# Thirteen weight loads of the first attention, issued with batch 6 instead of batch 1

## The chip, the cores and the metric

The kernel runs on one core of a Trainium2 chip. The metric is the device time of one execution in microseconds (us); lower is better. The core has five engines that run their own instruction streams and meet at semaphores: TensorE (PE, with PEld for its weight loads), VectorE (DVE), ScalarE (ACT), GpSimd (POOL) and SyncE (SP). SP computes nothing here; it issues transfers. POOL issues transfers too, on a queue of its own.

## The reference

Two blocks of gated cross-attention, each followed by a mixture of experts, on `x` of 8 batches x 256 rows x 256 columns:

```python
x = x + tanh(g_xattn[0]) * L0_xattn(ctx_2048, layernorm(x), b, seq_len)    # 16 heads of 16, the first attention
x = x + tanh(g_ffn[0])   * L0_ffn(layernorm(x), router_w, router_b, expert_w, expert_b)   # top 1 of 8 experts
x = x + tanh(g_xattn[1]) * L1_xattn(ctx_2048, layernorm(x), masks, W_src, W_tgt, W_out, ...)   # 8 heads of 32
x = x + tanh(g_ffn[1])   * L1_ffn(layernorm(x), wg, shared_w1, shared_w2, expert_w1, expert_w2) # top 8 of 64 + shared
```

The first attention uses no weight matrix: the queries are the normalised `x`, the keys and values are the two halves of `ctx_2048`. Its logits get a bias `b` and a mask, then softmax over the 256 keys, then the values.

## The kernel before, in words

The program is a row of blocks, and every engine ends a block before any begins the next: `setup`, `attn0` (the first attention), `ffn0`, `attn1`, `route`, `experts`. Setup ends at 20.9 us and attn0 at 177.4 us of the profiled span; the experts take the second half.

**attn0** walks over the 8 batches, two buffers (slots) deep: batch b uses slot b % 2. For each batch PE, DVE and ACT do this, with the row's line number:

- PE's `max_pass` (L605) multiplies the queries with a narrow (bf16) copy of the keys, `kzb`, for each of 16 heads, and DVE's `maximum` (L426) reduces each result to the maximum of a row. This runs one batch ahead: the passes of batch b + 1 stand between the other work of batch b. The first pass of a batch waits on `kb_loaded[s]`, the narrow keys of its slot.
- PE's `scores` (L619) multiplies queries and full-width keys, `kz`; they come in four groups of four heads, each counted in `sc_ready`. The first group of a batch waits on `kv_loaded[s]`, the nine transfers of its slot. ACT takes the exponentials (`pt`, L528).
- PE's `values` (L633) multiplies them with `vaug`, the values in a padded layout, which POOL copies from the loaded `vraw` (`pad_values`, L388); L591 and L573 turn queries, L650 turns the result.

**Who loads what.** SP's list is `load(b)` for b = 0..7: batches 0 and 1 need the four bias rows of `kz` alone (L148; their keys came in setup). From batch 2 on SP first waits until the scores of batch b - 2 are done (`sc_ready`) and the values of batch b - 2 have been copied (`v_padded`), and then issues four transfers of keys (L140), one of values (L141) and four of biases (L148), nine in all. POOL loads the narrow keys: `narrow(b)` issues four transfers of keys (L155) and four of biases (L160). POOL's order is queries of batch b + 1, `pad_values(b)`, `narrow(b + 1)`; `pad_values(b)` waits for the nine transfers of batch b and for the values of batch b - 2.

`steps` unrolls batches 0 and 1, loops over 2 to 5, and unrolls 6 and 7, so that b is a plain number for 0, 1, 6 and 7 only.

**The weights.** `load_weights` issues thirteen transfers that attn0 itself never reads: the experts of ffn0 (`ew0`), the projections of attn1 (`w_tgt`, `w_src`, `w_out`), the shared expert of the last stage (`shared`), the routers and the bias vectors. They go into `wring` and a few small tiles, which no other instruction of attn0 touches. SP waits for all thirteen (`weights_in`) at the end of its part of attn0, and so does the end of the block. All of SP's transfers go on one queue (q1 in the profile), POOL's on another (q0).

Of the kernel before, what the change touches and what calls it, by code (L numbers as in the profile page):

```python
# [27 lines left out]
B, S, D = 8, 256, 256  # L28
# [49 lines left out]
def steps(eng, n, body, slots=2):  # L78


    for k in range(slots):
        body(k, 0, k)
    with eng.Fori(1, n // slots - 1) as i:
        for k in range(slots):
            body(slots * i + k, i, k)
    for k in range(n - slots, n):
        body(k, n // slots - 1, k % slots)


def clear(eng, spent):  # L90

    for s in spent:
        eng.sem_clear(s)


def apart(eng):

    eng.nop(nofuse=True)  # L98
# [38 lines left out]
def load_keys(sp, g, a, b, s):  # L137

    for j in range(4):
        sp.dma_start(g.kz[32 * j + 2:32 * j + 2 + DH0, s, :, :], head_keys(a, b)[j]).then_inc(g.kv_loaded[s], 16)  # L140
    sp.dma_start(g.vraw[:, s, :, :],  # L141
                 a["ctx"][ds(b, 1), :, D:2 * D].rearrange("o (k p) d -> p (o k) d", p=P)).then_inc(g.kv_loaded[s], 16)


def load_biases(sp, g, b, s):

    for j in range(4):
        sp.dma_start(g.kz[32 * j:32 * j + 2, s, :, :], g.bm_dram[ds(b, 1), :, :, :].rearrange("o r g k -> r (o g) k")  # L148
                     ).then_inc(g.kv_loaded[s], 16)
# [150 lines left out]
def attn0(nc, g, a):  # L300
    G = H0 // 4
    with ExitStack() as ctx:
# [28 lines left out]
        def known(b, below):  # L331
            return isinstance(b, int) and b < below

        @block.sync
        def _(sp):
            def load(b, i, s):
                if known(b, 2):
                    load_biases(sp, g, b, s)
                else:
                    sp.wait_ge(sc_ready, G * (b - 1))  # L340
                    sp.wait_ge(v_padded, b - 1)
                    apart(sp)
                    load_keys(sp, g, a, b, s)
                    load_biases(sp, g, b, s)
                if isinstance(b, int) and b == 1:
                    load_weights()

            def load_weights():

                for dst, name in ((g.ew, "ew0"), (g.w_tgt, "w_tgt"), (g.w_src, "w_src"), (g.w_out, "w_out"), (g.sw, "shared"),  # L350
                                  (g.eb, "eb0"), (g.rw, "router_w"), (g.b_tgt, "b_tgt"),
                                  (g.b_key, "b_key"), (g.b_val, "b_val"), (g.b_out, "b_out"), (g.wg, "wg")):
                    sp.dma_start(dst, a[name]).then_inc(weights_in, 16)
                sp.dma_start(g.rb, a["router_b"].partition_broadcast(P)).then_inc(weights_in, 16)

            steps(sp, B, load)
            clear(sp, spent)
            sp.wait_ge(weights_in, 13 * 16)
# [2207 lines left out]
```

## Time and profile before

| | |
|---|---|
| three runs | 1294.79, 1295.45 and 1297.45 us; median 1295.45 us |
| the profiled execution | 1297.0 us, of which the span is 1294.9 us |
| PE busy, share of the span | 88% |
| DVE, POOL, ACT | 55%, 43%, 41% |
| transfers | 231.98 MB, mean 179 GB/s |
| mean granted clock of TensorE | 0.946 |

The span is the time from the first to the last instruction that the profile shows; the rest of the profiled execution's time, 2.1 us, lies around it. A busy share is an average over stages with different limits, so what matters for this change is read from the stretch of attn0 alone.

### The profile page before, as it was taken

The page shows a single profiled execution, that of the slowest core. Times are in us where ns is not written, and L with a number is a line of the kernel's source. Part 1 is how long each engine was busy: PE and PEld are TensorE (multiplying, and loading weights), DVE is VectorE, ACT ScalarE, POOL GpSimd, SP SyncE. Part 2 cuts the span into 40 slices and gives each one's busy share as a digit, 9 for nine tenths or more (in the row PEclk, how much of TensorE's full clock was granted, in tenths as well). Part 3 has the DMA queues.
Part 4 walks back from the last instruction along what each step waited for, and adds up shares of the span by engine and source line. Part 5 has one row for each costly group of instructions (what it writes and reads, how often), then busy time and mean ns, then how long its engine had stood idle before and what let it go on. Part 6 is the DMA issues. An engine that isn't in the chain of part 4 may idle for free.

```text
span 1294.9 us, 26687 instructions
## 1 busy us (share of the span) xinstructions
PE 1135.3 (88%) x9338; PEld 992.9 (77%) x9338; DVE 713.9 (55%) x1619; ACT 535.7 (41%) x883; POOL 557.1 (43%) x679
## 2 busy tenths in 40 slices
PE   1898976827999959998699999999999999999992
PEld 0455554526777638997699999999999999999991
DVE  4677744454677668988254444454444544444541
ACT  1567631202443426666144334434444444434430
POOL 4344102341433372333312555555455556455544
PEclk9999976959999978999799999999999999999996
DMA  7311131428566433101377888888888878889812
GB/s 204 137 45 44 23 106 53 135 66 198 156 159 159 107 150 105 37 31 33 91 290 257 287 284 294 284 266 286 285 272 300 283 260 295 281 270 304 282 21 25
DMA packets 100228, 231.98 MB, mean 179 GB/s; under 512 B 16353, under 2 KB 70489, under 8 KB 99770
## 3 DMA queue, kind: packets, MB, share of 16 engines
q1 hardware_dynamic: 74410, 197.12, 44.8%
q0 software_dynamic: 21584, 29.91, 10.8%
q10 hardware_dynamic: 4160, 4.00, 1.2%
q8 instruction: 42, 0.69, 0.2%
q14 instruction: 32, 0.26, 0.1%
HBM read 202.86 MB, written 29.23 MB: 179 GB/s over the span
## 4 chain that ended last, share of the span: by engine, by line
PE 48%; DMA 1%; issue 1%; POOL 0%; ACT 0%; DVE 0%; POOLq 0%
PE ps L2391 33%; PE ps L128 10%; PE ps L2411 4%; PE ps L2377 1%; DMA out<-zq,to_b 1%; PE ps L2375 0%; POOL out L2208 0%; POOL out L2211 0%; DVE zq L2289 0%; ACT xt L2322 0%; ACT xt L2324 0%; POOLq L98 0%
## 5 line engine op out<-in xcount | busy, mean ns | idle before, releaser
L2391 PE MATMUL ps<-xt,wring 128*128 128x160 f32 x3072 | 442.2, 301 | 0.7 <-ACT xt L2324 0.7
L2391 PEld LDWEIGHTS ps<-xt,wring 128*128 128x128 f32 x3072 | 423.7, 191 | 7.7 <-issue 6.6
L2258 DVE TENSOR_TENSOR gt<-ps,sil 128x384 f32<-128x384 f32 x128 | 71.0, 555 | 324.9 <-ACT sil L2331 324.9
L2208 POOL DMA_INDIRECT out<-za,to_a x64 | 102.8, 1607 | 205.8 <-DVE zq L2289 95.8
L2331 ACT ACTIVATE sil<-ps 128x480 f32<-128x480 f32 x128 | 73.2, 572 | 260.6 <-PE ps L2391 260.6
L128 PE MATMUL ps<-w_hi,gt_hi 128*128 128x256 f32 x384 | 115.3, 300 | 0.0
L128 PE MATMUL ps<-w_lo,gt_hi 128*128 128x256 f32 x384 | 108.4, 282 | 0.0
L128 PE MATMUL ps<-w_hi,gt_lo 128*128 128x256 f32 x384 | 108.4, 282 | 0.0
L2346 ACT ACTIVATE gt_hi<-gt 128x384 fp32r<-128x384 f32 x128 | 67.0, 524 | 95.7 <-DVE gr L2259 95.7
L426 DVE TENSOR_REDUCE qpad<-ps 128x2 f32<-128x512 f32 x128 | 83.7, 688 | 32.6 <-PE ps L605 32.0
L2211 POOL DMA_INDIRECT out<-zq,to_b x64 | 85.6, 1337 | 19.5 <-issue 19.5
L2175 POOL DMA_INDIRECT xa<-table,rows_a x61 | 64.4, 1056 | 50.7 <-POOL rows_a L2172 39.0
L1188 POOL TENSOR_TENSOR wring<-wring 128x1024 f32<-128x1024 f32 x16 | 37.8, 2360 | 102.2 <-ACT wring L1377 102.2
L528 ACT ACTIVATE pt<-ps,bm 128x1024 f32<-128x1024 f32 x64 | 67.8, 1111 | 33.4 <-PE ps L619 32.7
L1743 POOL TENSOR_TENSOR gt_lo<-wring,gt_hi 128x256 fp32r<-128x256 f32 x48 | 35.6, 748 | 95.5 <-ACT gt_hi L1948 86.9
L128 PEld LDWEIGHTS ps<-w_hi,gt_hi 128*128 128x128 f32 x384 | 73.2, 191 | 0.4 <-issue 0.4
L128 PEld LDWEIGHTS ps<-w_lo,gt_hi 128*128 128x128 f32 x384 | 73.3, 191 | 0.0
L128 PEld LDWEIGHTS ps<-w_hi,gt_lo 128*128 128x128 f32 x384 | 73.3, 191 | 0.0
L2264 DVE TENSOR_TENSOR gt_lo<-gt,gt_hi 128x384 fp32r<-128x384 f32 x128 | 70.6, 551 | 0.6 <-ACT gt_hi L2346 0.6
L128 PE MATMUL ps<-yt_hi,sw_hi 128*128 128x256 f32 x192 | 58.0, 302 | 6.4 <-DVE wring L1847 6.3
L1456 PE MATMUL ps<-ctx_t,wring 128*128 128x256 f32 x128 | 33.4, 411 | 26.5 <-PEq L721 26.5
L2270 DVE TENSOR_TENSOR w_lo<-w2x,w_hi 128x1536 fp32r<-128x1536 f32 x32 | 56.0, 1751 | 0.0
(300 smaller groups left out, 2343.9 us busy)
## 6 DMA issues: line engine op xcount, KB each, us to landing
wring<-in_experts SPq DMA_DIRECT2D x148, 768.0 KB, 5.6
w2x<-in_experts SPq DMA_DIRECT2D x32, 768.0 KB, 7.4
wring<-in_experts SPq DMA_DIRECT2D x16, 576.0 KB, 6.2
ks<-k_dram SPq DMA_DIRECT2D x24, 256.0 KB
qs<-q_dram SPq DMA_DIRECT2D x24, 256.0 KB
k_dram<-kparts SPq DMA_DIRECT2D x8, 512.0 KB, 2.9
q_dram<-qparts SPq DMA_DIRECT2D x8, 512.0 KB, 4.2
ctx_t<-in_ctx_t ACTq DMA_DIRECT2D x6, 512.0 KB, 5.1
```

Of the source, the lines that this page charges most:

```text
L128: ins = pe.matmul(out, lhs[a], rhs[b], start=start and n == 0, stop=stop and n == 2)
L426: dve.tensor_reduce(qpad[:, s, :, h, 0], ps[:, MB + h % 2, :].rearrange("p (k c) -> p k c", k=QT), AX.X, ALU.max, negate=True).then_inc(ma ...
L528: act.activation(pt[:, n % 2, k, :, :], ps[:, SB:SB + 4, k * S:(k + 1) * S], ACT.Exp, bias=g.bm0[:, k, ds(b, 1)]).then_inc(pt_ready, 1)
L2175: pool.indirect_dma_start(xa[:, s, :], None, g.table, bass.IndirectOffsetOnAxis(ap=rows_a[:, s:s + 1], axis=0)).then_inc(gathered[s], 16)
L2208: pool.indirect_dma_start(a["out"], bass.IndirectOffsetOnAxis(ap=to_a[:, s % 2:s % 2 + 1], axis=0), za[:, s, :], None, compute_op=ALU.add) ...
L2211: pool.indirect_dma_start(a["out"], bass.IndirectOffsetOnAxis(ap=to_b[:, s % 2:s % 2 + 1], axis=0), zq[n, p, :], None, compute_op=ALU.add) ...
L2258: dve.tensor_tensor(gt[:, s % 2, f, :], up[:, :, 0:P], sil[:, h, :, 0:P], ALU.mult)
L2264: dve.tensor_tensor(gt_lo[:, s % 2, f, :], gt[:, s % 2, f, :], gt_hi[:, s % 2, f, :].bitcast(F32), ALU.subtract).then_inc(lo_ready, 1)
L2270: dve.tensor_tensor(w2_lo[:, s % 2, :, :], w2[s], w2_hi[:, s % 2, :, :].bitcast(F32), ALU.subtract).then_inc(lo_ready, 1)
L2331: act.activation(sil[:, h, :, :], ps[:, UP + 2 * h, 0:HF * CAP].rearrange("p (f c) -> p f c", c=CAP), ACT.Silu).then_inc(sil_ready, 1)
L2346: act.activation(gt_hi[:, s % 2, f, :], gt[:, s % 2, f, :], ACT.Copy).then_inc(hi_ready, 1)
L2391: ins = pe.matmul(ps[:, UP + 2 * h + n, f * CAP:(f + 1) * CAP], w1[s % RING][:, d, c:c + P], xt[:, s, d, :], start=(d == 0), stop=(d == 1))
```

## The change

The condition under which SP issues the thirteen transfers names another batch:

```diff
@@ attn0, SP's load(b, i, s)
                     load_keys(sp, g, a, b, s)
                     load_biases(sp, g, b, s)
-                if isinstance(b, int) and b == 1:
+                if isinstance(b, int) and b == B - 2:
                     load_weights()
```

`B` is 8. No other line differs, and the instruction lists of PE, DVE, ACT and POOL are the same in both kernels. On SP the thirteen rows leave the place behind the bias rows of batches 0 and 1. There, before, at the entry to attn0 (L334):

```order
L334 UNCONDITIONAL_BRANCH
L148 DMA kz<-bm_dram 2x1024 x8
L353 DMA wring<-in_ew 128x4096
L353 DMA wring<-in_w_tgt 128x512
L353 DMA wring<-in_w_src 128x2048
L353 DMA wring<-in_w_out 128x1024
L353 DMA wring<-in_shared 128x4608
```

and now, where the loop over batches 2 to 5 (L83) follows at once:

```order
L334 UNCONDITIONAL_BRANCH
L148 DMA kz<-bm_dram 2x1024 x8
L83 UNCONDITIONAL_BRANCH
L83 ISA
L140 ISA
```

The rows from `ew` on are gone from here; SP comes to its first wait of the loop that much earlier. The second place is behind the loop's end, where batches 6 and 7 are issued. SP's rows there before:

```order
L83 COMPARE_AND_BRANCH
L140 DMA kz<-in_ctx_t 16x4x256 [waits sc_ready,v_padded]
L140 DMA kz<-in_ctx_t 16x4x256 x3
L141 DMA vraw<-in_ctx 128x2x256
L148 DMA kz<-bm_dram 2x1024 x4
L140 DMA kz<-in_ctx_t 16x4x256 [waits sc_ready,v_padded]
```

and now, from the last rows of batch 6 to the first of the thirteen:

```order
L140 DMA kz<-in_ctx_t 16x4x256 x3
L141 DMA vraw<-in_ctx 128x2x256
L148 DMA kz<-bm_dram 2x1024 x4
L353 DMA wring<-in_ew 128x4096
L353 DMA wring<-in_w_tgt 128x512
```

and from the last of the thirteen to the first of batch 7:

```order
L353 DMA b_out<-in_b_out 128x256
L353 DMA wg<-in_wg 128x128
L354 DMA rb<-in_router_b 128x8
L140 DMA kz<-in_ctx_t 16x4x256 [waits sc_ready,v_padded]
L140 DMA kz<-in_ctx_t 16x4x256 x3
```

All nine transfers of batch 6 stand ahead of the thirteen, and all nine of batch 7 behind them, on the same queue; the first row of batch 7 has a wait of its own.

## Rows read from the trace of the kernel before

**Rows 1.** The page: engines' busy us, share and instructions; then attn0's waits, 0 to 190 us.
```profile
PE 1135.3 (88%) x9338; PEld 992.9 (77%) x9338; DVE 713.9 (55%) x1619; ACT 535.7 (41%) x883; POOL 557.1 (43%) x679
...
DVE qpad L426 <- PE ps L605: 32.0, 46, 1.5
...
PE ps L605 <- DVE qpad L426: 13.3, 18, 0.8
```

**Rows 2.** Timeline of SP: start us, us, what it issued; the weights and their neighbours.
```profile
20.96 2.34 SPq L148 DMA_DIRECT2D kz<-bm_dram  x8
23.35 0.37 SPq L353 DMA_DIRECT2D wring<-in_ew  x1
...
32.51 1.40 SPq L354 DMA_DIRECT2D rb<-in_router_b  x1
...
122.14 1.74 SPq L140 DMA_DIRECT2D kz<-in_ctx_t  x4
...
124.39 1.27 SPq L148 DMA_DIRECT2D kz<-bm_dram  x4
138.79 1.74 SPq L140 DMA_DIRECT2D kz<-in_ctx_t  x4
...
141.05 1.22 SPq L148 DMA_DIRECT2D kz<-bm_dram  x4
```

**Rows 3.** Windows: length, busy (instructions) by engine, granted clock, transfer share, GB/s.
```profile
24.00:30.00 6.00, 3.49 (x15) 1.77 (x16) 2.19 (x10) 2.57 (x4) 2.17 (x5) 1.00 0.95 344
36.00:42.00 6.00, 4.75 (x28) 2.60 (x32) 4.91 (x9) 0.60 (x1) 0.00 (x0) 1.00 0.85 328
42.00:48.00 6.00, 5.58 (x43) 3.24 (x38) 3.30 (x6) 2.61 (x3) 3.51 (x6) 1.00 0.02 8
128.00:134.00 6.00, 5.22 (x67) 3.16 (x67) 5.11 (x10) 4.21 (x6) 6.00 (x13) 1.00 0.20 23
172.00:190.00 18.00, 11.43 (x63) 10.38 (x56) 9.94 (x42) 5.00 (x9) 0.98 (x6) 0.68 0.46 145
```

**Rows 4.** DVE's L426 in 24:42 and in 60:76: count, ns min/median/max, when.
```profile
L426 DVE TENSOR_REDUCE qpad<-ps x16: 681/688/694, 28.6 to 41.3; 128x2 f32<-128x512 f32 x16
...
L426 DVE TENSOR_REDUCE qpad<-ps x16: 681/689/694, 59.3 to 74.9; 128x2 f32<-128x512 f32 x16
```

**Rows 5.** Narrow biases issued under the weights' load, and narrow loads of batch 7.
```profile
L160 POOL DMA_DIRECT2D kzb<-bm_dram x1: 511/511/511, 25.0 to 25.0; - x1
DMA to landing us min/median/max: 8.1/8.1/8.1
...
DMA to landing us min/median/max: 1.8/2.0/2.1
```

**Rows 6.** Timeline of POOL, PE and ACT about batches 6 and 7.
```profile
129.83 0.60 POOL L388 COPY vaug<-vraw 128x512 f32<-128x512 f32 x1
130.39 2.12 POOL L155 DMA_DIRECT2D kzb<-in_ctx_t  x4
132.47 2.05 POOL L160 DMA_DIRECT2D kzb<-bm_dram  x4
142.86 0.41 PE L605 MATMUL ps<-kzb,qtb 32*128 32x256 bf16 x4
...
157.33 0.49 PE L619 MATMUL ps<-qt,kz 32*128 32x256 f32 x3
...
179.02 0.40 ACT L934 ACTIVATE eb_hi<-eb 8x256 fp32r<-8x256 f32 x1
```

**Rows 7.** Timeline of PE early in attn0: the first passes of batches 0 and 1.
```profile
27.94 0.61 PE L605 MATMUL ps<-kzb,qtb 32*128 32x256 bf16 x4 [0.82 <-ACT qtb L507]
...
42.57 0.67 PE L605 MATMUL ps<-kzb,qtb 32*128 32x256 bf16 x4
```

**Rows 8.** Landing of `xa`, gathered by POOL in the experts, and a stretch there.
```profile
DMA to landing us min/median/max: 2.9/4.0/8.0
...
700.00:740.00 40.00, 40.00 (x335) 38.60 (x334) 19.81 (x45) 16.17 (x26) 21.47 (x26) 1.00 0.84 277
```

## The prediction

> **What bounds the kernel now.** I read the page first, and then only the stretch in which the change works. Over the whole span PE is the busiest engine, with 88% [rows 1], and most of its time belongs to the experts, which the change doesn't touch. The thirteen transfers are issued at 23 us and would be issued at about 126 us, both inside attn0, so the second view is that stage's list of waits. Its large entries are engines that wait for engines: DVE for PE's passes (32.0 us in 46 waits), PE for DVE's maxima (13.3 us in 18) [rows 1]. PE and DVE hand the narrow passes to and fro, ACT's exponentials hang on PE, and no entry of PE, DVE or ACT behind the setup names a transfer. So the question is not how fast the weights come, but whether something that PE needs soon shares the transfer engines with them.
>
> The timeline of SP gives the load its place: issue from 23.35 to 33.91 us (32.51 + 1.40), 10.56 us in all [rows 2]. The windows give its length: the transfer engines are 0.95 busy from 24 to 30 us, still 0.85 from 36 to 42, and 0.02 from 42 to 48 [rows 3]. The load therefore lasts 18 us, from 24 to 42.
>
> **The change, part by part.**
>
> *What goes away at 23 us.* To be worth something there, the load must hold up work that the end depends on. PE's first pass of batch 0, at 27.94 us, was released by ACT, after 0.82 us of idle time [rows 7]. The narrow biases of batch 1 do feel the load: the last of them, issued at 25.0 us, landed 8.1 us later, at 33.1 [rows 5]. But PE's first pass of batch 1 came at 42.57 us, with no wait before it [rows 7]; 9.5 us were spare. Nor does the stream of writes slow VectorE: sixteen reductions took 688 ns in the median under the load and 689 ns without it [rows 4]. I take the gain as 0. It can't be below nothing; the other bound is 0.8 us, if the 0.82 us of idle time were really a transfer's and not ACT's.
>
> *SP's own time.* SP finishes the nine issues of batch 6 at 125.66 us (124.39 + 1.27) and comes to batch 7 at 138.79, when PE's scores release it [rows 2]. The thirteen issues take the 10.56 us that they took before and end at 136.2. They fit, with 2.6 us over; cost 0. Without that gap each us over would delay only batch 7's wide loads, which have room (below).
>
> *What the load meets now.* Issue moves by 102.4 us (125.66 in place of 23.30, which is 20.96 + 2.34), so the load lies at about 126.4 to 144.4 us. At that place the transfer engines are nearly free before: 0.20 busy from 128 to 134 us [rows 3]. What little stands there matters, though, because it has a date. There are four things.
>
> First, batch 6's nine wide loads stand ahead of the weights in the same queue, issued by 125.66. POOL copies their values at 129.83 [rows 6], 4.2 us later. They are not overtaken; cost 0. If they were late, POOL's narrow loads behind that copy would be late by as much.
>
> Second, **POOL's eight narrow loads of batch 7**. They are issued from 130.39 to 134.52 us, in the middle of the load, on POOL's queue but on the same transfer engines, and PE's first pass of batch 7 is at 142.86 us [rows 6]. The last of the eight is issued at about 134.0 (134.52 less the 0.51 us of one issue, rows 5). Before, this group landed within 2.1 us [rows 5], so some 6.7 us were spare. Under the load three rows bound the landing. The best is 2.1 us, as without it. The nearest is the narrow bias at 25.0 us, the same kind of transfer under the same weights: 8.1 us, which gives 142.1, 0.8 us before it is wanted. A third kind, gathers of POOL in the experts while the transfer engines are 0.84 busy, landed after 4.0 us in the median and 8.0 at worst [rows 8]. The worst case is that the eight wait until the load is over and need their usual 2.1 us then: 146.5, and PE would stand for 3.6 us. I take 8.1 us, as the row nearest in kind, and so 0. But the margin of 0.8 us is thin, and the row of 8.1 us is a transfer of biases: four of the eight bring keys and are larger.
>
> The Trainium skill, in "DMA: Bandwidth & Descriptors", section "Queues, rings and completion order", says that each transfer engine goes round the queues that have work and drains a whole packet from one before it turns to the next. The 8.1 us against some 2 us agree with a small transfer that waits for pieces of large ones; no run here yet shows how many such turns eight loads in a row would need.
>
> Third, batch 7's wide loads. They are issued from 138.79 to 142.27 us, now behind the weights in the same queue, and PE first wants them for batch 7's scores at 157.33 [rows 2, 6]. The load ends at 144.4; even with 4 us for their own landing they are there 9 us early. Cost 0.
>
> Fourth, the weights themselves. The first instruction that reads any of them is ACT's, on the biases of ffn0's experts, at 179.02 us [rows 6], after the end of attn0, where SP waits for all thirteen. That is 34 us after the load's end; cost 0.
>
> **The sum.** 0 to 0.8 us of gain, taken as 0; SP's issues 0; narrow loads 0 to 3.6 us, taken as 0; the rest 0. The profiled execution took 1297.0 us, 2.1 us more than its span of 1294.9, and would stay at 1297.0. It lies 1.55 us above the median of the runs shown, so against that median the forecast is 1295.45, written as **1295.5 us**. I count as no change what lies within 0.2%, or 2.6 us, about what a measurement of this kernel can tell; the three runs themselves spread over 2.7 us.
>
> **Rivals.**
>
> *The narrow loads of batch 7 come late (slower).* Behind that pass PE's list holds the turning of batch 6's queries, the values of batch 5 and the next scores, so ACT and DVE stop too, and nothing in attn0 gives the time back: a stall is paid in full. It begins where the last load takes more than 8.9 us from issue (142.86 - 134.0) and passes 2.6 us where it takes more than 11.5. At the bound it costs 3.6 us: 1299.1. For it speak the margin of 0.8 us, the larger key transfers, and that `shared`, the shared expert, is the last large one in SP's order and so in flight when the load nears its end at 144.4. Against it speaks that no small transfer in this trace took more than 8.1 us, and that a load which was issued 17 us earlier has by then drained most of its bytes. A stall could also let TensorE's clock fall: where PE worked sparsely, from 172 to 190 us, the granted clock was 0.68 [rows 3], and four narrow products take 0.67 us at the lower level (1.2 GHz) at 42.57 us and 0.41 at the higher (2.4 GHz) at 142.86 [rows 6, 7]. Six us of PE's work at the lower level would add some 2 us (6 x (1 - 0.41/0.67) = 2.3): 1301.
>
> By the skill's rule on turns between queues, if each of the eight narrow loads took a turn of its own with a piece of a weight transfer ahead of it, the last would come out with the end of the load, which is this rival.
>
> *The early stretch gets faster.* Without the load something in 24 to 42 us runs earlier that the profile puts down to an engine. PE's idle time there is 2.5 us in the window from 24 to 30 and 1.25 in that from 36 to 42 [rows 3]; to gain over 2.6 us most of it would have to be the transfers' doing. A gain of 3 us would give 1292.5. Against it stands that every named releaser is an engine with its own row, and that the reductions are equally long.
>
> *Batch 7's wide loads decide (slower).* If the load lasted twice as long in its new place, to 162.4 us, PE would wait 5 us and more at 157.33: 1300.5. Nothing in attn0 competes on that scale: before, the engines moved 0.20 of their time there [rows 3].
>
> *It changes nothing at all* is the forecast itself; the order shows that the transfers do move, so it can't fail by staying where it was.
>
> **How the numbers follow.** No change within 0.2%: 0.77, which takes in a stall under 2.6 us. Narrow loads late by more: 0.14. Wide loads late: 0.02. Early stretch faster by over 0.2%: 0.07. So faster 0.07, same 0.77, slower 0.16. The range goes down by the early bound of 0.8 us and by the 0.7 us that the lowest run lies under the median, to 1293.9, and up to the stall's bound of 3.6 us, 1299.1, rounded to 1299.2. Outside are the lower clock with the late wide loads above, and part of the gain below, together under 0.2.
>
> **What the profile after would show.** SP's thirteen rows from about 125.7 to 136.2 us; a transfer share near 0.95 from 126 to 144, and nearly none from 26 to 42; no difference in PE's rows up to 120 us; narrow biases of batch 1 landing after about 2 us; POOL's copy still near 129.8; the last narrow load of batch 7 landing near 142, and PE's pass at 142.9 without a wait. The prediction is wrong if that pass waits for a transfer of POOL, if scores near 157.3 wait for one of SP, or if rows of PE before 120 us come earlier.

## The result, and the profile after

The changed kernel took 1302.1 us in the median of 14 runs (1299.9 to 1313.21), the kernel before 1295.7 us in the median of 14 (1293.09 to 1301.07). The ratio is 1.0057 with a 95% interval of 1.0035 to 1.0078: slower by 6.4 us in the medians. The forecast was no change.

The profiled execution took 1302.03 us, its span is 1300.1 us. First attn0's waits again, as in [rows 1]: engine, line, what it waited for, us in total, times, longest.

```profile
DVE qpad L426 <- PE ps L605: 38.7, 46, 4.7
...
PE ps L605 <- DVE qpad L426: 13.4, 18, 0.8
...
PE ps L605 <- issue: 3.7, 1, 3.7
```

On PE one entry is new: it stood for 3.7 us, once, ahead of a narrow pass, and the profile names no releaser ("issue"). DVE's longest wait for PE grew to 4.7 us. The timeline of SP, POOL and PE shows where, against [rows 2, 6]:

```profile
124.93 0.36 SPq L353 DMA_DIRECT2D wring<-in_ew  x1
...
132.43 1.75 SPq L354 DMA_DIRECT2D rb<-in_router_b  x1
138.08 4.49 SPq L140 DMA_DIRECT2D kz<-in_ctx_t  x4
```
```profile
129.12 0.60 POOL L388 COPY vaug<-vraw 128x512 f32<-128x512 f32 x1
129.68 2.12 POOL L155 DMA_DIRECT2D kzb<-in_ctx_t  x4
131.76 2.06 POOL L160 DMA_DIRECT2D kzb<-bm_dram  x4
150.12 0.61 POOL L388 COPY vaug<-vraw 128x512 f32<-128x512 f32 x1 [16.30 <-DMA kz<-bm_dram]
184.97 0.24 POOL L800 IOTA iota_row<- 128x128 f32 x1 [34.24 <-POOLq L302]
```
```profile
141.24 1.15 PE L619 MATMUL ps<-qt,kz 32*128 32x256 f32 x16
146.12 0.61 PE L605 MATMUL ps<-kzb,qtb 32*128 32x256 bf16 x4 [3.73 <-issue]
146.66 1.11 PE L591 MATMUL ps<-ident,qpad 128*128 128x128 f32 x4
...
164.83 0.49 PE L619 MATMUL ps<-qt,kz 32*128 32x256 f32 x3
```

Up to batch 6's scores the changed kernel is 0.7 us ahead (POOL's copy at 129.12 against 129.83 in [rows 6]). This lead is no gain of the change. It begins at the second group of batch 0's scores, before and then changed:

```profile
46.01 1.91 PE L619 MATMUL ps<-qt,kz 32*128 32x256 f32 x13
...
46.05 1.02 PE L619 MATMUL ps<-qt,kz 32*128 32x256 f32 x13
```

The same 13 products take 1.91 us at 151.36 in the changed kernel, where the granted clock is 0.50, and 1.02 at 164.96, where it is 1.00. So PE still ran at the lower level at 46 us before and at the higher one in the changed kernel, although the windows show 1.00 in both [rows 3]: this early in the trace the row lengths are the better guide. Which of the two it is goes with the execution and not with the load: two runs below have 1.02 with the early load (at 46.57, held narrow loads) and 1.91 without it (at 46.39, rows of 8 KB).

PE's first pass of batch 7 comes at 146.12 instead of 142.86: 3.3 us late, 3.9 with the lead counted. At batch 7's first scores, 164.83 against 157.33, another 4.2 us are gone. POOL's first row of ffn0 (L800), which marks the end of attn0, stands at 184.97 against 177.47: 7.5 us later. Counted from POOL's copy of batch 6, which takes the lead out, it is 55.85 us against 47.64: 8.2 us.

The landing of POOL's eight narrow loads, from the tile's answers for stretches of their issue; the last row is all eight:

```profile
DMA to landing us min/median/max: 6.8/6.8/6.8
...
L155 POOL DMA_DIRECT2D kzb<-in_ctx_t x2: 535/538/540, 130.8 to 131.3; - x2
DMA to landing us min/median/max: 8.1/9.7/11.3
...
L160 POOL DMA_DIRECT2D kzb<-bm_dram x2: 533/535/537, 132.8 to 133.3; - x2
DMA to landing us min/median/max: 11.8/12.3/12.7
...
DMA to landing us min/median/max: 6.8/11.6/12.7
```

In [rows 5] all eight landed within 2.1 us. Here the first key load took 6.8 us, the fourth 11.3, and the last bias load, issued at 133.3, took 12.7: it landed at 146.0, and PE began at 146.12. That is the wait without a name.

The windows show what came behind it, with columns as in [rows 3]: length, busy by engine, granted clock, transfer share, GB/s.

```profile
124.00:142.00 18.00, 16.23 (x200) 9.73 (x202) 14.18 (x28) 11.69 (x15) 7.19 (x13) 1.00 0.99 353
143.00:150.00 7.00, 3.88 (x28) 1.61 (x28) 1.29 (x2) 2.54 (x4) 0.00 (x0) 0.56 0.75 139
150.00:158.00 8.00, 7.22 (x62) 4.32 (x61) 4.86 (x9) 2.42 (x3) 0.61 (x1) 0.53 0.00 0
```

The load fills the transfer engines from 124 to 142 us, as it did from 24 to 42. After PE's standing the granted clock is 0.56 and 0.53, the lower level (1.2 GHz) for most of 143 to 158 us; four turnings (L591) take 1.11 us.

### The profile page after: what moved, and what is told of

Read it like the earlier page. It is cut to its first block and busy times, and to the rows that moved or that the text cites. A ratio compares the mean times of both kernels' runs of the same rounds, so it can differ in the third digit from the quotient of the medians.

```text
span 1300.1 us, 26686 instructions
## 1 busy us (share of the span) xinstructions
PE 1139.3 (88%) x9337; PEld 994.9 (77%) x9338; DVE 715.2 (55%) x1619; ACT 535.6 (41%) x883; POOL 559.1 (43%) x679
## 5 line engine op out<-in xcount | busy, mean ns | idle before, releaser
L426 DVE TENSOR_REDUCE qpad<-ps 128x2 f32<-128x512 f32 x128 | 83.7, 688 | 39.3 <-PE ps L605 38.7
L605 PE MATMUL ps<-kzb,qtb 32*128 32x256 bf16 x256 | 41.8, 298 | 18.0 <-DVE qpad L426 13.4
```

The source lines that it names most:

```text
L426: dve.tensor_reduce(qpad[:, s, :, h, 0], ps[:, MB + h % 2, :].rearrange("p (k c) -> p k c", k=QT), AX.X, ALU.max, negate=True).then_inc(ma ...
L605: ins = pe.matmul(ps[:, MB + h % 2, k * S:(k + 1) * S], qtb[r:r + 32, s, h // 4, k * P:(k + 1) * P], kzb[r:r + 32, s, h // 4, :], start=Tr ...
```

## The experiments

All carry the whole computation. What is judged of the mechanism is the end of attn0 (L800 in the kernel before); the ratio holds the later stages as well, whose time varies from one execution to the next. The ratios are to the kernel before.

**The load behind batch 7's loads.** Against the changed kernel:

```diff
-                if isinstance(b, int) and b == B - 2:
+                if isinstance(b, int) and b == B - 1:
                     load_weights()
```

> The thirteen weight loads go one batch later still, behind batch 7's own loads (issue from about 142 us). Theory A (POOL's narrow loads of the next batch come late because they share the transfer engines with the weights): no narrow load is left to be late, PE's first pass of batch 7 is at 142 to 143 us without a wait, attn0 ends near 177.5 us as before (before 177.47, changed 184.97), ratio to before 1.000 within 0.002. Theory B (a load of 6.5 MB in the later part of attn0 costs time whatever it meets, or the end of the block waits for it): attn0 ends at 181 us or later, ratio 1.003 or more.

Measured: 1296.68 us, ratio 1.0007 (0.9993 to 1.0021). PE's first pass of batch 7, the load's window, and the end of attn0:

```profile
142.05 0.41 PE L605 MATMUL ps<-kzb,qtb 32*128 32x256 bf16 x4
...
142.00:160.00 18.00, 16.02 (x207) 8.93 (x199) 12.79 (x24) 12.73 (x15) 0.61 (x1) 1.00 0.95 370
...
176.66 0.24 POOL L800 IOTA iota_row<- 128x128 f32 x1 [31.84 <-POOLq L302]
```

The same bytes, later still, with the transfer engines 0.95 busy, cost nothing in attn0: 47.64 us from POOL's copy of batch 6 (129.02) to its end, as before. Theory B falls: neither a late load nor the end of the block is the cause.

**The load in rows of at most 4 KB, and of at most 8 KB.** Against the changed kernel; the second has 2048 for 1024, and `16 * 16`.

```diff
-                    sp.dma_start(dst, a[name]).then_inc(weights_in, 16)
+                    n = dst.shape[-1]
+                    for c in range(0, n, 1024):
+                        sp.dma_start(dst[:, c:min(c + 1024, n)], a[name][:, c:min(c + 1024, n)]).then_inc(weights_in, 16)
...
-            sp.wait_ge(weights_in, 13 * 16)
+            sp.wait_ge(weights_in, 21 * 16)
```

> The changed kernel with the large weight loads cut by columns, so that a row of one partition has at most 4 KB in place of 16, 8 or 18 KB; same bytes, same place, 21 loads in place of 13. Theory A1 (the transfer engines take turns between SP's and POOL's queue row by row, so a narrow row waits for one weight row): a narrow row waits some 0.2 us in place of 0.6 to 0.8, the last narrow load of batch 7 lands 4 to 7 us after its issue, PE does not wait at its first pass of batch 7, attn0 ends near 178 us, ratio 1.000 to 1.002. Theory A2 (it is the bytes: the engines are full for 18 us and POOL's share is what is left): the last narrow load still takes 11 us or more, attn0 ends near 185, ratio 1.005.

> As the cut to 4 KB, but rows of at most 8 KB, 16 loads. Theory A1 (turns row by row): a row of 8 KB takes about 0.28 us against 0.15 for 4 KB and 0.7 to 0.8 for 18 KB, so the last narrow load lands between the 7.9 us of 4 KB rows and the 12.7 us of the uncut ones, about 9 to 10 us after issue; PE waits 0 to 1 us, attn0 ends at 177 to 179 us, ratio 1.000 to 1.002. Theory A2 (bytes alone, the 4 KB case being luck of place): 11 us or more and a stand of 2 us or more.

Measured: 4 KB 1295.57 us, ratio 0.9993 (0.9979 to 1.0007); 8 KB 1298.35 us, ratio 1.0015 (0.9997 to 1.0032). Landing of the eight narrow loads, PE's first pass of batch 7 and the end of attn0, for 4 KB:

```profile
DMA to landing us min/median/max: 7.0/7.5/7.9
...
142.10 0.41 PE L607 MATMUL ps<-kzb,qtb 32*128 32x256 bf16 x4
...
176.70 0.24 POOL L802 IOTA iota_row<- 128x128 f32 x1 [24.88 <-POOLq L302]
```

and for 8 KB:

```profile
DMA to landing us min/median/max: 6.5/8.7/9.2
...
143.66 0.40 PE L607 MATMUL ps<-kzb,qtb 32*128 32x256 bf16 x4 [0.25 <-issue]
...
178.25 0.24 POOL L802 IOTA iota_row<- 128x128 f32 x1 [26.89 <-POOLq L302]
```

With the load at the same place, and still filling the transfer engines, the longest landing falls from 12.7 us (rows up to 18 KB) to 9.2 and 7.9. The 8 KB cut stands just at the edge: PE waits 0.25 us. Bytes alone (A2) are refuted; what counts, beside a delay of the first row (below), is the size of the piece that a narrow row waits behind. The 8 KB landing lies within the 9 to 10 us expected; the 7.9 us at 4 KB miss the 4 to 7 a little, as the first narrow row comes late in each case (below).

**PE kept busy while it waits.** The changed kernel, ahead of the first pass of batch 7:

```diff
+                if h == 0 and isinstance(b, int) and b == B - 1:
+                    pe.wait_ge(max_used, H0 * b - 1)
+                    for _ in range(26):
+                        pe.transpose(ps[:, MB, 0:P], g.ident[:, :], g.ident[:, :])
```

> The changed kernel with 26 turnings of the identity on PE, written to the bank that the first pass of batch 7 overwrites, ahead of that pass and ahead of its wait for the narrow keys; about 3.8 us of work in place of the 3.73 us of idle time. Theory A (3.9 us of standing and then 4.2 us of the lower clock, which follows the standing): the pass is still at about 146 us, the clock stays at the higher level, attn0 ends at about 181 us, ratio about 1.003. Theory C (the load itself slows the engines' work after 142 us, the clock is not the cause): attn0 ends near 185 us, ratio 1.005 or more.

Measured: 1301.36 us, ratio 1.0037 (1.0020 to 1.0054). The turnings (L602 in this kernel), the pass behind them, the clock and the end:

```profile
129.56 0.60 POOL L388 COPY vaug<-vraw 128x512 f32<-128x512 f32 x1
...
142.73 3.06 PE L602 MATMUL ps<-ident 128*128 128x128 f32 x26
146.47 0.40 PE L609 MATMUL ps<-kzb,qtb 32*128 32x256 bf16 x4 [0.68 <-issue]
...
143.00:150.00 7.00, 5.54 (x63) 4.09 (x65) 2.48 (x4) 3.25 (x4) 0.00 (x0) 1.00 0.88 166
...
181.05 0.24 POOL L804 IOTA iota_row<- 128x128 f32 x1 [29.22 <-POOLq L302]
```

The turnings fill 3.06 us of the gap, less than the 3.8 expected, and PE stands for 0.68. The pass is as late as in the changed kernel, the clock stays at the higher level (2.4 GHz), and attn0 ends at 181.05 us in place of 184.97. From POOL's copy of batch 6 to that end it is 51.49 us, against 47.64 before and 55.85 changed. That parts the 8.2 us: 3.9 (51.49 - 47.64) are the standing, 4.4 (55.85 - 51.49) the lower clock. Theory C falls. The ratios alone, 1.0037 and 1.0057 with intervals that overlap, would not part the two kernels; the traces of attn0 do, as the three in which PE didn't stand there (before, the load behind batch 7's, the 4 KB rows) have 47.63 to 47.64 us from copy to end.

**The narrow loads late, without the load.** The kernel before, weights with batch 1, POOL's narrow loads of batch 7 held back:

```diff
                 if not known(b, 2):
                     pool.wait_ge(max_ready, H0 * (b - 1))
+                    if b == B - 1:
+                        pool.wait_ge(pv_done, G * (B - 3) + 3)
```

> The kernel before, weights with batch 1, but POOL issues the narrow loads of batch 7 only when the third group of values of batch 5 is done (issue from about 140.5 to 144.6 us in place of 130.4 to 134.5); nothing else loads there. Theory A (lateness of these loads is all that the change costs): they land at about 146.5, PE stands about 3.8 us at its first pass of batch 7, the clock falls behind it, attn0 ends at about 185 us, ratio about 1.005. Theory C (the load on the transfer engines has costs of its own beside the lateness): attn0 ends at 181 us or earlier, ratio 1.003 or less.

Measured: 1304.36 us in the median of 6 runs, ratio 1.0066 (1.0045 to 1.0086).

```profile
140.75 2.13 POOL L155 DMA_DIRECT2D kzb<-in_ctx_t  x4 [10.67 <-issue]
...
146.24 0.61 PE L607 MATMUL ps<-kzb,qtb 32*128 32x256 bf16 x4 [3.52 <-issue]
...
143.00:150.00 7.00, 3.76 (x28) 1.61 (x28) 1.29 (x2) 2.75 (x4) 1.98 (x5) 0.58 0.15 19
...
185.15 0.24 POOL L802 IOTA iota_row<- 128x128 f32 x1 [34.63 <-POOLq L302]
```

With the transfer engines all but idle (0.15) the lateness alone gives the same standing, the same fall of the clock and the same end of attn0 (185.15 and 184.97; from the copy of batch 6, at 129.49 here, 55.66 and 55.85 us). The load has no cost of its own beside it.

**The load with batch 4.** The kernel before, SP's list unrolled:

```diff
-            steps(sp, B, load)
+            for b in range(B):
+                load(b, b // 2, b % 2)
...
-                if isinstance(b, int) and b == 1:
+                if b == 4:
                     load_weights()
```

> SP's list unrolled and the thirteen weight loads issued uncut with batch 4, at about 92 us. Theory A (any place where POOL's narrow loads fall into the load costs the same): the narrow loads of batch 5 take about 12 us, PE stands some 4 us at the first pass of batch 5, near 109 us, the clock falls behind it, attn0 ends near 185 us, ratio about 1.005. Theory D (it is special to batch 6, where the unrolled end of the loop begins on every engine): no standing, attn0 ends near 177, ratio 1.000.

Measured: 1305.06 us in the median of 6 runs, ratio 1.0063 (1.0043 to 1.0083).

```profile
DMA to landing us min/median/max: 6.6/10.9/12.5
...
113.68 0.61 PE L606 MATMUL ps<-kzb,qtb 32*128 32x256 bf16 x4 [3.23 <-DMA kzb<-bm_dram]
...
115.00:123.00 8.00, 7.22 (x52) 3.60 (x54) 4.06 (x9) 3.18 (x4) 7.20 (x13) 0.50 0.21 31
...
187.93 0.24 POOL L801 IOTA iota_row<- 128x128 f32 x1 [31.84 <-POOLq L302]
```

Much the same standing, 3.2 us, now at the first pass of batch 5, and this time the profile names the narrow loads. Nothing is special to batch 6. The end of attn0 lies 3 us beyond the 185 expected. Of these, 0.7 us were there before the load (POOL's copy of batch 4 at 96.85 against 96.11 before), and the lower clock lasted longer: 0.50 from 112 to 126 us and 0.70 from 126 to 130, against some 144 to 157 in the changed kernel.

**The narrow loads of batch 7 issued first.** The changed kernel, POOL's order turned for batch 7 alone:

```diff
+                if b == B - 2:
+                    narrow(b + 1, (b + 1) % 2)
                 if b + 1 < B:
                     queries(b + 1, (b + 1) % 2)
                 pad_values(b, b // 2, b % 2)
-                if b + 1 < B:
+                if b + 1 < B - 1:
                     narrow(b + 1, (b + 1) % 2)
```

> The changed kernel, but POOL issues the narrow loads of batch 7 ahead of the queries of batch 7 and of the copy of batch 6's values, from about 125 us in place of 129.7. Theory A (only the landing before 142 us matters): issued some 4.5 us earlier they meet the same load, land by about 141 us, PE does not wait, attn0 ends near 177 us, ratio within 0.002 of 1. Theory E (the load's first and biggest rows hold them as long again, so an earlier issue gains nothing): the last lands at 144 us or later, attn0 ends at 180 us or later, ratio 1.003 or more.

Measured: 1295.7 us, ratio 0.9999 (0.9984 to 1.0014).

```profile
126.49 2.04 POOL L155 DMA_DIRECT2D kzb<-in_ctx_t  x4 [8.05 <-PE ps L607]
...
DMA to landing us min/median/max: 7.9/9.4/9.9
...
143.44 0.41 PE L607 MATMUL ps<-kzb,qtb 32*128 32x256 bf16 x4
...
178.03 0.24 POOL L802 IOTA iota_row<- 128x128 f32 x1 [25.63 <-POOLq L302]
```

Issue begins 3.2 us earlier (126.49 against 129.68) under the uncut load, and 4.5 us earlier if counted back from the pass: 16.95 us ahead of it, against 12.47 before [rows 6]. It still takes 9.9 us, but the last is issued at 130.0 and landed by 139.9, before the pass at 143.44. PE does not wait and the loss is gone: Theory E falls. No version beat the kernel before: it hides the load already, and the cures only bring its time back.

## Why the prediction was wrong

The failed step is the second of the four things that the load meets: "I take 8.1 us, as the row nearest in kind, and so 0." The narrow loads took up to 12.7 us. The text saw what was wrong with that row, that biases are smaller than keys, and chose it all the same. The bias of 4 KB at 25.0 us has two rows and stood behind three loads like it, which landed after 6.5 to 6.8 us; the four key loads of batch 7 bring 32 KB each, 64 rows of 512 bytes by the code, and the four bias loads queue behind them: they took 11.8 to 12.7 us, although each has only two rows. A landing under load had to be priced by the whole group in the queue, not by one transfer of it.

Point by point:

- *What goes away at 23 us is worth 0*: borne out. With the load gone (the transfer share from 24 to 42 us is 0.02 in the changed kernel) PE's waits for DVE's maxima in attn0 are the same to 0.1 us (13.4 against 13.3). The prediction named rows of PE before 120 us that come earlier as a sign of being wrong. They do come earlier, but the lead of 0.7 us at batch 6 is the clock's (above), not the load's; the copy also came 0.3 us early, at 129.49, in the run that kept the early load (held narrow loads).
- *SP's issues fit*: borne out. They ran from 124.93 to 134.18 (132.43 + 1.75), and batch 7's began at 138.08. Batch 7's four key issues took 4.49 us in place of 1.74 [rows 2], which PE never waited for.
- *Batch 6's wide loads are not overtaken*: borne out; POOL's copy at 129.12 came without a wait.
- *Batch 7's wide loads have room*: borne out. POOL's copy waited for them until 150.12, but PE's scores at 164.83 did not.
- *The weights are early enough*: borne out, as the run with the load behind batch 7 also shows.
- *The slower rival*: this is what happened, at a chance of 0.14. Its decisive point, 11.5 us from issue, was passed. Its standing was about right: 3.6 us bounded, 3.9 by the run with PE kept busy. The clock behind it was undersized: 2.3 us for an assumed six us of work, where the same run gives 4.4. The row of 0.67 us behind that price, at 42.57, stands where the windows show a granted clock of 1.00 [rows 3]; by its length it was at the lower level all the same. Putting the clock outside the range left its upper end at 1299.2, a stall alone. The two together are 8.2 us in the profiled attn0; the medians differ by 6.4, and the interval of the ratio, some 4.5 to 10 us, holds both.

The Trainium skill's rule, in "DMA: Bandwidth & Descriptors", section "Queues, rings and completion order", that transfer engines take turns between queues, would have given the slower rival, as the prediction worked out; here the trace agrees on the turns. On their size it differs from the page's typical packet of about 9 to 17 descriptors: in the stretch in which both queues were served, 56 packets of POOL's went to 57 of SP's (below), and the measurement decides.

What stays open is the last stages: attn0 alone ended 7.5 us late, the profiled span 5.2 us. One span says little of them: the kernel before alone ran from 1292.05 us (mean granted clock 0.949) to 1300.53 (0.941) in 23 runs, and the profiled execution of the held narrow loads, with the same end of attn0 as the change, took 1310.19 us, the longest of its six. What moves the clock in those stages was not tried.

## What to carry to other kernels

A bulk transfer without a deadline is not free because its stretch looks idle: list every small transfer that is issued within its length, and compare the time each has left with the landing of its whole group behind the bulk's rows, not with one small transfer's. Where the bulk must stay, cut its rows, or issue the small loads ahead of it. Price a stall of PE twice, once for the standing and once for the clock behind it: here 3.9 and 4.4 us. And compare two traces from a row shortly ahead of the place that changed, as they can stand apart before it: the same copy came at 129.02 to 130.18 us here.

## What the runs showed of the hardware

Packets of the two queues in the changed kernel, from 138 to 141 us and then from 130.5 to 133 us (queue: packets, MB, share of the engines' time):

```profile
q1 hardware_dynamic: 57, 1.03, 93.1%
q0 software_dynamic: 56, 0.03, 6.8%
```
```profile
q1 hardware_dynamic: 214, 0.98, 95.6%
```

First, SP's queue (q1) and POOL's (q0) are served one for one: 57 packets and 56, but 1.03 MB against 0.03. To each small row there goes one row of 18 KB, so POOL gets half of the turns and 3% of the bytes. With rows of 4 KB, from 135 to 138 us, POOL moved three times as much:

```profile
q1 hardware_dynamic: 252, 0.93, 85.5%
q0 software_dynamic: 246, 0.10, 25.4%
```

Second, POOL's first row did not move until 133.5 us, 3.8 us after the first issue at 129.68, though SP's rows went by all the time: q0 has no packet from 129.7 to 133.5. Without the load, in the kernel before, the wait from issue (130.39) to the first packet was 1.2 us. With 4 KB rows q0 has none from 129.7 to 133.8 either, so this part of the delay doesn't follow the size of a row; what holds the first row was not found.

Third, a standing of 3.7 us at PE's higher clock was followed by the lower level for most of 143 to 158 us (granted clock 0.56 and 0.53). Filled with work that nothing needs, the same gap cost no clock (1.00 from 143 to 150 us).
